# Attention layers with an expert feed-forward: value product by key tiles, parameter loads between transfers, and another place for splitting the weights

### Which function is being tuned?

```python
def attention(x, W_qkv, W_r, W_o, u, v, ...):
    for i in range(L):                                    # L = 4
        q, k, val = split(h @ W_qkv[i])
        kr = (r @ W_r[i]).reshape(s_len, H, DH)
        AC = einsum('bqhd,bkhd->bhqk', q + u, k)
        BD = einsum('bqhd,khd->bhqk', q + v, kr)
        prob = softmax((AC + BD) * inv_sqrt_d, axis=-1)
        vec = einsum('bhqk,bkhd->bqhd', prob, val)
        h = layer_norm(h + vec @ W_o[i], ln1_g[i], ln1_b[i])
        ff = relu(h @ W_ff1[i] + b_ff1[i]) @ W_ff2[i] + b_ff2[i]
        h = layer_norm(ff, ln2_g[i], ln2_b[i])
    return h
x = x + ga * attention(layernorm(x) * (1 + ca) + sa, ...)
x = x + gb * experts(layernorm(x) * (1 + cb) + sb, ...)   # top 2 of 8
```

### What does the change do?

The value product takes two key tiles at a time over all 512 queries, where it took all four key tiles over 256 queries: half as many products, each twice as wide. The two semaphores of a pair's transfers become one, so both halves wait for all 16. The parameters of a layer are loaded in two groups, after the first and second pair of the layer's second item, and not after its first item; the loop of the items in a layer is unrolled on SyncE. At the start the loads of output, feed-forward and norm parameters go behind others, and some operations of POOL and VectorE change their order. In the loop the split of the raw weights on POOL goes from step 9 to step 4, and the store of the parts from pair 3 to pair 2.

```diff
-    MOVED = 16 * KT * KT // 2
+    MOVED = 16 * KT * KT
...
-    SPLIT_AT, LOW_H_AT = 9, 26
+    SPLIT_AT, LOW_H_AT = 4, 26
...
-        mv_in = [[sem(f"mv{i}{half}_in") for half in "ab"] for i in range(2)]
+        mv_in = [sem(f"mv{i}_in") for i in range(2)]
...
-            def load_o(l):
+            def load_ff(l):
                 sp.dma_start(WF1[:, :], wf1_d[l]).then_inc(ld_o, 16)
                 sp.dma_start(WF2[:, :, :], wf2_d[l].rearrange("(a p) d -> p a d", p=P)).then_inc(ld_o, 16)
                 sp.dma_start(BF1[:, :], bf1_d[l]).then_inc(ld_o, 16)
+
+            def load_ln(l):
                 for n, row in enumerate((ln1g_d, ln1b_d, ln2g_d, ln2b_d)):
                     sp.dma_start(LN[:, n, :], row[l].partition_broadcast(P)).then_inc(ld_o, 16)
                 sp.dma_start(LN[:, 4, :], bf2_d[l].partition_broadcast(P)).then_inc(ld_o, 16)
...
-            load_wo(0)
-            load_o(0)
...
                         sp.dma_start(terms_d.rearrange("l p (h t) s -> t (l p h) s", t=2)[n], term.bitcast(F32)).then_inc(c_out, 16)
+                    load_wo(0)
+                    sp.wait_ge(c_out, 32)
+                    sp.wait_ge(zero_ok, 2)
+                    for p in range(2):
+                        load_terms(0, p)
...
-            sp.wait_ge(c_out, 32)
-            sp.wait_ge(zero_ok, 2)
-            for p in range(2):
-                load_terms(0, p)
+            load_ff(0)
+            load_ln(0)
...
-                                     ).then_inc(mv_in[p % 2][i // 2], 16)
+                                     ).then_inc(mv_in[p % 2], 16)
...
                     if p == 0:
                         load_raw(next_l, it, b)
-                    if p == 3:
+                    if p == 2:
                         store_parts(next_l, it, b)
...
-            def next_o(l, it):
-                wait_alone(sp, h2_ok, it + 2)
-                load_o(l)
+            def next_ln(l, it):
+                wait_alone(sp, h2_ok, it + 1)
+                load_ln(l)
...
-                load_item(l, it, 0, l, nl, {2: lambda: next_wo(l, it)})
-                next_o(l, it)
-                with sp.Fori(1, B - 1) as b:
-                    load_item(l, sp.snap(l * B + b), b, l, nl)
-                it = sp.snap(l * B + (B - 1))
-                load_item(l, it, B - 1, nl, nl, after={1: lambda: next_w(nl, it, 0), 4: lambda: next_w(nl, it, 1)})
+                for b in range(B):
+                    it = sp.snap(l * B + b)
+                    if b == 0:
+                        load_item(l, it, b, l, nl, {2: lambda: next_wo(l, it)})
+                    elif b == 1:
+                        load_item(l, it, b, l, nl, after={0: lambda: next_ln(l, it), 1: lambda: load_ff(l)})
+                    elif b < B - 1:
+                        load_item(l, it, b, l, nl)
+                    else:
+                        load_item(l, it, b, nl, nl, after={1: lambda: next_w(nl, it, 0), 4: lambda: next_w(nl, it, 1)})
...
-            pool.wait_ge(norm_ok, 1)
-            pool.wait_ge(ld_raw0, 32)
-            nc.gpsimd.tensor_copy(WQK[:, 0], RAW0).then_inc(wh_ok, 1)
-            low_h(hh_ok, 1)
             sum_k(0, 0, 0, FIRST, [1, 1])
             high_k(0, 0)
             low_k(0, 0)
             low_q(0, FIRST, [1, 1])
+            pool.wait_ge(ld_raw0, 32)
+            nc.gpsimd.tensor_copy(WQK[:, 0], RAW0).then_inc(wh_ok, 1)
+            low_h(hh_ok, 1)
...
-                    for half in range(2):
-                        wait_alone(dve, mv_in[p % 2][half], moves + (p // 2 + 1) * MOVED)
+                    wait_alone(dve, mv_in[p % 2], moves + (p // 2 + 1) * MOVED)
...
             def values(p, half, pairs, moves):
 
-                wait_alone(pe, mv_in[p % 2][half], moves + ((p + 2) // 2 + 1) * MOVED)
                 if half == 0:
+                    wait_alone(pe, mv_in[p % 2], moves + ((p + 2) // 2 + 1) * MOVED)
                     wait_alone(pe, vec_in, pairs + (p + 3))
-                for a in range(KT):
+                for a in range(2 * half, 2 * half + 2):
                     for h in range(2):
                         r = slice(h * DH, (h + 1) * DH)
-                        ins = mm(PVB[r, half * 256:half * 256 + 256], VV[:, p % 4, a, r],
-                                 PT[:, p % 2, 2 * half:2 * half + 2, h, a, :], start=(a == 0), stop=(a == KT - 1))
+                        ins = mm(PVB[r, :], VV[:, p % 4, a, r], PT[:, p % 2, :, h, a, :], start=(a == 0), stop=(a == KT - 1))
                 if half:
                     ins.then_inc(pv_ok, 1)
```

More of the change, by code:

```diff
@@ L390, in next_wo @@
                 load_wo(l)
-            def next_o(l, it):
-                wait_alone(sp, h2_ok, it + 2)
-                load_o(l)
+            def next_ln(l, it):
+                wait_alone(sp, h2_ok, it + 1)
+                load_ln(l)
             with sp.Fori(0, L) as l:
-                it = sp.snap(l * B)
                 nl = sp.snap((l + 1) & (L - 1))
-                load_item(l, it, 0, l, nl, {2: lambda: next_wo(l, it)})
-                next_o(l, it)
-                with sp.Fori(1, B - 1) as b:
-                    load_item(l, sp.snap(l * B + b), b, l, nl)
-                it = sp.snap(l * B + (B - 1))
-                load_item(l, it, B - 1, nl, nl, after={1: lambda: next_w(nl, it, 0), 4: lambda: next_w(nl, it, 1)})
+                for b in range(B):
[8 more added lines that the diff above has]
+                        load_item(l, it, b, nl, nl, after={1: lambda: next_w(nl, it, 0), 4: lambda: next_w(nl, it, 1)})
                 next_w(nl, it, 2)
@@ L615, in _ @@
                     nc.scalar.copy(HTS[:, 0, :], HTC[:, :]).then_inc(hh_ok, 1)
-                if key == ("v", 0):
-                    act.wait_ge(wl_ok, 1)
                 if key == ("q", 0):
@@ L802, in _ @@
             v.tensor_copy(HTC[:, :], PVB[:, :]).then_inc(htc_ok, 1)
+            signed_gate(link)
             dve.wait_ge(wh_ok, 1)
             v.tensor_tensor(WQK[:, 1], RAW0, WQK[:, 0].bitcast(F32), ALU.subtract).then_inc(wl_ok, 1)
-            signed_gate(link)
             dve.wait_ge(wl_ok, 1)
@@ L809, in _ @@
             dve.wait_ge(zero_ok, 2)
-            for signal, n in ((exp_ok, 4), (mv_in[0][0], MOVED), (mv_in[0][1], MOVED), (act_ok, 1), (pv_ok, 1), (o_in, 1)):
+            for signal, n in ((exp_ok, 4), (mv_in[0], MOVED), (act_ok, 1), (pv_ok, 1), (o_in, 1)):
                 dve.sem_inc(signal, n)
```

### What did one profiled run look like?

The page is one execution under the profiler, slowest core; times in us unless marked ns, Lnnn a source line. Parts: engine busy times, 40 slices in busy tenths (PEclk is TensorE's granted clock), DMA queues, the critical chain, the costliest instruction groups (busy, mean ns, idle before and its releaser), DMA issues.

```text
span 2285.7 us, 48018 instructions
## 1 busy us (share of the span) xinstructions
PE 2039.1 (89%) x13462; PEld 1329.1 (58%) x13462; DVE 1688.6 (74%) x2743; ACT 1482.0 (65%) x3392; POOL 1291.2 (56%) x1471
## 2 busy tenths in 40 slices
PE   7998998998989998989898999898999895499888
PEld 2655665665656565656565666565666563266666
DVE  6877786776777877767777787677787773677776
ACT  4676776675767776767676777676777672256554
POOL 6666676665666766666666676666676662100000
PEclk9999999999999999999999999999999997799999
DMA  8677776777777777877776778776777687000000
GB/s 298 167 175 185 179 191 169 177 192 190 182 186 183 183 174 181 200 181 192 188 180 161 187 182 204 183 191 173 183 184 184 162 212 223 1 1 5 5 5 5
DMA packets 168379, 365.77 MB, mean 160 GB/s; under 512 B 39768, under 2 KB 74840, under 8 KB 166880
## 3 DMA queue, kind: packets, MB, share of 16 engines
q1 hardware_dynamic: 168160, 363.14, 63.4%
HBM read 70.17 MB, written 18.09 MB: 39 GB/s over the span
## 4 chain that ended last, share of the span: by engine, by line
PE 50%; SPq 18%; DVE 12%; issue 12%; ACT 4%; DMA 2%; POOL 1%; DVEq 1%; POOLq 0%; ACTq 0%
SPq L343 15%; PE SB L1105 13%; PE PVB L1118 9%; PE PJ L1224 6%; PE SB L1215 4%; DVE MIN L853 3%; PE PJ L1073 3%; PE PJ L1065 3%; PE PJ L1051 3%; PE OAC L1127 2%; PE PJ L1045 2%; DVE TR L870 2%; ACT PR L642 2%; ACT PR L654 2%; DMA PT<-TR 2%
## 5 line engine op out<-in xcount | busy, mean ns | idle before, releaser
L642 ACT ACTIVATE PR<-SB,MIN 128x512 f32<-128x512 f32 x1024 | 697.0, 691 | 430.6 <-DVE MIN L853 430.0
L853 DVE TENSOR_REDUCE MIN<-SB 128x2 f32<-128x1024 f32 x512 | 622.5, 1216 | 404.7 <-PE SB L1105 404.1
L478 POOL TENSOR_SCALAR PR<-PR,RC 128x512 f32<-128x512 f32 x770 | 523.8, 693 | 525.0 <-DVE RC L858 525.0
L870 DVE STREAM_TRANSPOSE TR<-PR 128x1024 f32<-128x1024 f32 x514 | 629.4, 1225 | 39.3 <-DMA PT<-TR 30.4
L1118 PE MATMUL PVB<-PT,VV 128*64 128x256 f32 x4160 | 511.2, 388 | 19.0 <-DMA PT<-TR 19.0
L1118 PEld LDWEIGHTS PVB<-PT,VV 128*64 128x64 f32 x4160 | 279.8, 137 | 219.4 <-issue 105.4
L1105 PE MATMUL SB<-KH,QH 64*128 64x512 f32 x1024 | 260.7, 505 | 125.8 <-issue 86.5
L1105 PEld LDWEIGHTS SB<-KH,QH 64*128 64x128 f32 x1024 | 97.3, 186 | 324.5 <-issue 197.5
L642 ACT ACTIVATION_READ_ACCUMULATOR PR<-SB,MIN 128x1 f32 x1024 | 211.3, 206 | 0.0
L1105 PE MATMUL SB<-KL,QH 64*128 64x512 f32 x1024 | 206.6, 398 | 0.0
L1105 PE MATMUL SB<-KH,QL 64*128 64x512 f32 x1024 | 206.4, 398 | 0.0
(11 more groups left out here) (135 smaller groups left out, 2892.8 us busy)
## 6 DMA issues: line engine op xcount, KB each, us to landing
PT<-TR SPq DMA_DIRECT2D x2064, 128.0 KB, 2.4
KR<-keys_of_positions SPq DMA_DIRECT2D x131, 256.0 KB, 2.8
keys_of_positions<-PT SPq DMA_DIRECT2D x8, 1024.0 KB, 6.5
weight_parts<-F SPq DMA_DIRECT2D x32, 256.0 KB, 2.9
F<-in SPq DMA_DIRECT2D x16, 256.0 KB, 3.7
Y<-H SPq DMA_DIRECT2D x16, 256.0 KB, 3.1
WQK<-weight_parts SPq DMA_DIRECT2D x8, 512.0 KB, 5.4
WQK<-weight_parts SPq DMA_DIRECT2D x8, 384.0 KB, 4.3
```

Of the source, the lines that this page charges most:

```text
L478: last = nc.gpsimd.tensor_scalar(pr, pr, RC[:, n % 4, h:h + 1], 1.0, ALU.mult, ALU.mult)
L642: nc.scalar.activation(PR[:, n % 4, h, :], SB[n % 2][:, h * 512:h * 512 + 512], ACT.Exp, bias=MIN[:, n % 4, h:h + 1], scale=-1.0, accum_ou ...
L853: v.tensor_reduce(MIN[:, n % 4, :], SB[n % 2][:, :].rearrange("p (h s) -> p h s", h=2), AX_X, ALU.min).then_inc(min_ok, 1)
L870: v.transpose(TR[:, p % 2, :, :, q, :].rearrange("p j a r -> p a j r"), PR[:, n % 4, :, :].rearrange("p h (k j r) -> p (h k) j r", k=KT, r ...
```

### What were the times without the change?

| what | value |
|---|---|
| time, median of 3 runs | 2285.44 us (2276.82 to 2292.28) |
| profiled execution: time, span | 2287.51 us, 2285.7 us |
| granted TensorE clock, mean | 0.959 |
| TensorE busy | 2039.1 us (89%) |
| VectorE busy | 1688.6 us (74%) |
| ScalarE busy | 1482.0 us (65%) |
| POOL busy | 1291.2 us (56%) |
| chain that ended last | PE 50%, SPq 18%, DVE 12%, issue 12%, ACT 4% |

### What was predicted before the run?

TensorE was taken to set the attention loop's pace, with each step also needing POOL's rescaled probabilities, transposed by in-order VectorE. From 2285 us, 130 of loss less 50 of gains gave 2365 us, range 2310 to 2415.

### What happened to the run time?

The kernel now needs 4.4% more time.

The changed kernel takes 2389.16 us (2387.26 to 2391.82, 4 runs), against 2288.86 us for the kernel before (2276.82 to 2295.86, 4 runs): a ratio of 1.0445, 95% interval 1.0396 to 1.0493, so about 100 us more.

A forecast was written before the change was run, and what follows sets the result against it.

The forecast's parts named there:

- POOL's wait: POOL, step 4 of the attention loop: reaches the split at 1231.49, waits 6.2 us per item for raw weights landing at 1237.7.
- TensorE can't make it up: Attention loop: TensorE runs dry while POOL's step 4 results come late, 7.2 us per item, and cannot recover it later.
- The sum of the loss: Attention loop, 16 items: 115 us from the late split, perhaps 15 us more for a lower clock after idle time.
- the transfer waits that hide behind the stall: Attention loop: waits for transfers now hidden behind the stall give back some 10 us, counted among the gains.
- The value product: Value product on TensorE, 511.2 us busy: same columns with half as many starts and weight loads save some 20 us.
- One wait for all transfers: First value product of a pair now waits for all 16 transfers: costs little beside the transfer waits given back.
- Parameters and start-up: Each layer's second item and start-up: parameters no longer delay transfers, stores go out earlier, about 20 us gained in all.
- The way to the other side: POOL's split: raw weights arrive earlier on a less crowded queue, only gains stay, 2240 us; faster by over 1% given 0.09.

### Why was the prediction right?

Forecast were 2365 us in a range of 2310 to 2415, and a slower kernel at 0.86; measured are 2389 us. The main cause is the one named: the split of the raw weights was moved on POOL from step 9 to step 4, ahead of the arrival of its input. With that one number put back the changed kernel took 2257.4 us, so it costs 132 us, 8.2 us per item; moved alone in the kernel before it took the time from 2288.5 to 2446.1 us.

**POOL's wait, forecast 6.2 us per item.** Measured are 7.7 us (123.3 us over 16 items): 6.1 us in twelve items, as forecast from one such item, but 9.1 us in the very first and 13.3 to 13.9 us in the first items of layers two to four. POOL's work follows in order, so the scaled probabilities for step 4 are late, and VectorE, which also works in order, waited 143.6 us for POOL where it had waited 1.1 us. With the same early split but the raw weights loaded ahead of the 16 transfers, POOL's wait fell to 1.4 us and the kernel took 2266.6 us. The wait for the load is thus some 123 of the 132 us; the other 9 us go to the split's own work in that place and to the load standing ahead of the transfers.

**TensorE can't make it up.** Right: idle time of 7.61 us in one item shows on TensorE, and a row of two score records behind it took 0.64 us where it had taken 0.40 us, at the lower of the clock's two levels (1.2 and 2.4 GHz; granted 0.50 there). The mean granted clock was 0.941 against 0.965 with the split put back.

**The sum of the loss, 130 us.** Measured are 132 us, and this is already net of the transfer waits that hide behind the stall: 26.2 us on VectorE with the split put back, none with the split early. The sum set 10 us for them among the gains, so its net loss was 120 us, against 132. Two terms were too small and partly cancel: VectorE waited 142 us more for POOL, not 115, and 26 us of transfer waits went, not 10. Between the profiled executions with the split early and put back, 2390.0 and 2259.8 us, TensorE's idle time differs by 106 us net, for which the sum had 105 (115 less 10), and its busy time, at the lower clock, by 24 us, for which it had 15.

**The value product, forecast a gain of 20 us by fewer starts and weight loads.** The size held, the mechanism did not. With this part alone, and the one wait for all 16 transfers that belongs to it, the kernel took 2264.5 us, 24 us less than before. But half a pair takes 1.94 us where it took 1.95 us, so starts and loads give nothing that shows; that the size held was luck. What pays is that TensorE's loop is 256 instruction records per item shorter (half of 256 matmuls and half of 256 weight loads). In the kernel before, instruction queue q8 moved 101 packets, and TensorE stood idle for 5.7 to 7.8 us at 10 of the 15 starts of an item behind another; with the wider products q8 moved 10, and the longest such gap was 1.6 us. When 256 short waits were put into TensorE's loop in their place, q8 moved 146 packets (and the other instruction queue, q14, 118 as before), gaps of 6.2 to 7.3 us stood at all 15 starts, and the time was 2361.9 us, some 25 us of it by the waits' own cost in the products. The Trainium skill, "Runtime: NRT & Kernel Launch", section "Instruction fetch mechanics", says that instructions are loaded in blocks of 16 KiB and that a jump to a block that isn't held stops the engine until it is loaded. The trace agrees on the size (1.65 MB in 101 packets are 16.3 KB each) and on the place of the gap, at the jump back. It does not agree on what is held: the page says that a jump target must lie in the current window of two such blocks, and that a block is 256 instructions, but here a loop of 1326 recorded instructions per item was repeated with no packet of q8, so the measurement decides.

**One wait for all transfers, said to cost little beside it.** This holds at most beside the stall and with the shorter loop. With the old products and the one wait the kernel took 2351.1 us, 65 us more than before; that run also loaded more instructions (146 packets, a gap at all 15 starts of an item), and the shares of the two are open. With both together, one wait and wider products, the gain is the 24 us above.

**Parameters and start-up, forecast 20 us.** This term was mis-sized. The scores of the first item start at 54.4 to 55.0 us in the three kernels with the new start-up and at 55.3 to 57.0 us in the five with the old one, 1.3 us earlier in the mean. All the changes but the split gave 31 us (2288.5 to 2257.4); less the 24 us of the value product, 7 us are left for the loads and the start. The parameter loads are taken from in front of the second item's first transfers and put behind those of its first two pairs. Between these two kernels the second items of the four layers became 0.9 to 2.3 us shorter, 5.6 us in all, and at 113.6 to 115.5 us they are still longer than the third and fourth items with about 110 us. What still makes them longer was not tested.

So the sum was 2285 + 130 - 50, and measured it is 2288 + 132 - 31. Of the 24 us by which 2365 was too low, 12 are the net loss taken too small and 13 the gain of the loads and the start taken too large; the value product gave 4 us more than its term, and the kernel before ran 3 us slower than in the sum.

**The way to the other side,** raw weights that arrive earlier because the queue is less crowded, did not occur: the load was issued 11.7 us after the first of the 16 transfers, and 11.75 us in the kernel before; it landed 3.4 us after its issue, in the median, and 3.7 us before. What an early arrival would give is shown by the run that loads them first: 2266.6 us, not 2240.

### What carries over to other kernels?

Before a consumer is moved earlier in an engine's program, look up when its transfer is issued, in the trace of the queue and not by the line that asks for it: here 16 transfers stand ahead of it and take 10 us to issue. On an engine that works in order, a wait delays all that stands behind it, and a busy share of 56% is no slack. If the consumer has to be early, move the load with it. And when instructions in a loop become fewer, read the instruction queue's packets and the idle time at the jump back, before the gain is put down to the arithmetic.

### What did the runs show of the hardware?

- Eight matmul records of 512 columns took 1.94 us, sixteen of 256 columns 1.95 us. Halving the number of these f32 products over the same columns saved no TensorE time (513.7 us busy after, 511.2 us before).
- Whether TensorE's instructions are loaded again in each pass of a loop depends on the loop's length. With 1326 TensorE records per item q8 moved 10 packets in all, in each of the four kernels of that length; with 1582 it moved 146, with 256-column products and with 512-column products and added waits alike. With 1590 it moved 101, and 92 with the split early, because at some starts of an item little or nothing had to be loaded. Why the loop of 1590 records was partly spared and the slightly shorter one of 1582 never was is not explained, and between 1326 and 1582 nothing was measured.
- The loading costs twice: 5.2 to 7.8 us of idle time at the starts of items where it shows, and then scores at the lower clock (0.63 or 0.64 us for a row of two records, not 0.40 us; granted clock 0.50 in the 6 us from 1212 in the kernel before).
